# Attention projections of queries and keys as three products of rounded parts

### Which function is being tuned?

```python
def _L1_attn_ref(latents, ln_gamma, ln_beta, Wq, Wk, Wv, Wo):
    ...
    x = (latents - mu) * jax.lax.rsqrt(var + 1e-05) * ln_gamma + ln_beta
    b, s, _ = x.shape
    q = (x @ Wq).reshape(b, s, HEADS, DIM_HEAD).transpose(0, 2, 1, 3)
    k = (x @ Wk).reshape(b, s, HEADS, DIM_HEAD).transpose(0, 2, 1, 3)
    v = (x @ Wv).reshape(b, s, HEADS, DIM_HEAD).transpose(0, 2, 1, 3)
    scale = 1.0 / np.sqrt(np.sqrt(DIM_HEAD))
    scores = jnp.einsum('bhqd,bhkd->bhqk', q * scale, k * scale)
    weights = jax.nn.softmax(scores.astype(jnp.float32), axis=-1).astype(scores.dtype)
    out = jnp.einsum('bhqk,bhkd->bhqd', weights, v)
    out = out.transpose(0, 2, 1, 3).reshape(b, s, HEADS * DIM_HEAD)
    return out @ Wo
```

### What does the change do?

The products of keys and queries take three F32R products in place of one F32 product: main part of the weights with main part of the input, main with rest, rest with main. The input is split into main and rest once per batch, at the end of the input stage, by ScalarE (main, a rounding copy) and VectorE (rest, the difference). The weights of the first two pairs are split there too; those of later pairs are split in the pairs stage, by ScalarE ahead of the second chunk of a pair and by GpSimd in the middle of that chunk. The projection of values stays as it was.

```diff
...
+        w_main = ph.sbuf("w_main", [P, 2, 2, P], F32R)
+        w_rest = ph.sbuf("w_rest", [P, 2, 2, P], F32R)
+        xa_main = ph.sbuf("xa_main", [P, SEQ], F32R)
+        xa_rest = ph.sbuf("xa_rest", [P, SEQ], F32R)
         w_o = ph.sbuf("w_o", [P, 2, D])
...
-    xaT, attnT, stat, six, two, gamma, beta, psum, ident, w_qkv, w_o = (
-        m[k] for k in "xaT attnT stat six two gamma beta psum ident w_qkv w_o".split())
+    xaT, attnT, stat, six, two, gamma, beta, psum, ident, w_qkv, w_o, w_main, w_rest, xa_main, xa_rest = (
+        m[k] for k in "xaT attnT stat six two gamma beta psum ident w_qkv w_o w_main w_rest xa_main xa_rest".split())
     with Phase(nc, f"_{b}") as su:
         xa = su.sbuf("xa", [P, TILES, D])
-        loaded, step, act_step, var_ready, rstd_rough, factors, normed, normed_act, turned, turned_sb, weights = (
-            su.sem(s) for s in "loaded step act_step var_ready rstd_rough factors normed normed_act turned turned_sb weights".split())
+        loaded, step, act_step, var_ready, rstd_rough, factors, normed, normed_act, turned, turned_sb, weights, w_rounded, xa_rounded, rests = (
+            su.sem(s) for s in "loaded step act_step var_ready rstd_rough factors normed normed_act turned turned_sb weights w_rounded xa_rounded rests".split())
         with nc.Block() as block:
...
                                             ALU.mult, ALU.add).then_inc(turned_sb, 1)
-                dve.wait_ge(turned_sb, CHUNKS)
+                for pair in range(2):
+                    dve.wait_ge(w_rounded, pair + 1)
+                    nc.vector.tensor_tensor(w_rest[:, pair], w_qkv[:, pair, 0:2, :], w_main[:, pair].bitcast(F32),
+                                            ALU.subtract).then_inc(rests, 1)
+                for c in range(CHUNKS):
+                    cols = slice(c * BANK, (c + 1) * BANK)
+                    dve.wait_ge(turned_sb, c + 1)
+                    dve.wait_ge(xa_rounded, c + 1)
+                    nc.vector.tensor_tensor(xa_rest[:, cols], xaT[:, cols], xa_main[:, cols].bitcast(F32),
+                                            ALU.subtract).then_inc(rests, 1)
+                dve.wait_ge(rests, 2 + CHUNKS)
...
                 layer_norm_act(nc, act, Steps(act, act_step), xa, TILES, stat, var_ready, rstd_rough, factors, 1, normed_act)
+                act.wait_ge(weights, 128)
+                for pair in range(2):
+                    nc.scalar.copy(w_main[:, pair], w_qkv[:, pair, 0:2, :]).then_inc(w_rounded, 1)
+                for c in range(CHUNKS):
+                    cols = slice(c * BANK, (c + 1) * BANK)
+                    act.wait_ge(turned_sb, c + 1)
+                    nc.scalar.copy(xa_main[:, cols], xaT[:, cols]).then_inc(xa_rounded, 1)
+                act.wait_ge(xa_rounded, CHUNKS)
+                act.wait_ge(w_rounded, 2)
...
+WEIGHTS_SPLIT_AT = 1
...
-def project(nc, dst, w, xaT, i):
+def project(nc, dst, w, parts, xaT, i):
...
     if i < 2 * CHUNKS:
-        return nc.tensor.matmul(dst, w[:, 1 - i // CHUNKS, :], xaT[:, piece(c)], start=True, stop=True)
+        w_main, w_rest, xa_main, xa_rest = parts
+        terms = ((w_main, xa_main), (w_main, xa_rest), (w_rest, xa_main))
+        for k, (left, right) in enumerate(terms):
+            last = nc.tensor.matmul(dst, left[:, 1 - i // CHUNKS, :], right[:, piece(c)], start=(k == 0), stop=(k == len(terms) - 1))
+        return last
     for j in range(TPC):
...
         km, kr, qm, qr = (t[:, 0] for t in (k_main, k_rest, q_main, q_rest))
+        parts = (m["w_main"][:, 0], m["w_rest"][:, 0], m["xa_main"], m["xa_rest"])
         with nc.Block() as block:
...
                         pe.wait_ge(raw_ready, old - BY_V + 1)
-                    project(nc, banks(psum, i % 4), w_qkv[:, 0], xaT, i).then_inc(proj_psum, 1)
+                    project(nc, banks(psum, i % 4), w_qkv[:, 0], parts, xaT, i).then_inc(proj_psum, 1)
...
     row_shift, row_ones, quarters = (m[k] for k in "row_shift row_ones quarters".split())
-    o_raw, den_g, rec = (m[k] for k in "o_raw den_g rec".split())
+    o_raw, den_g, rec, w_main, w_rest, xa_main, xa_rest = (
+        m[k] for k in "o_raw den_g rec w_main w_rest xa_main xa_rest".split())
     GC = PAIRS * CHUNKS
...
         shift = su.sbuf("shift", [P, 2 * TPC, 2], BF16)
-        (weights, out_weight, step, max_psum, max_read, shift_ready, shift_read, s_psum, p_ready, pv_done, added_g,
+        (weights, w_rounded, w_split, out_weight, step, max_psum, max_read, shift_ready, shift_read, s_psum, p_ready, pv_done, added_g,
          o_copied, rec_rough, rec_step, rec_ready, o_ready, rounded, use_full, freed_by_vector, freed_by_scalar) = (
             su.sem(s) for s in (
-                "weights out_weight step max_psum max_read shift_ready shift_read s_psum p_ready pv_done added_g "
+                "weights w_rounded w_split out_weight step max_psum max_read shift_ready shift_read s_psum p_ready pv_done added_g "
                 "o_copied rec_rough rec_step rec_ready o_ready rounded use_full freed_by_vector freed_by_scalar").split())
...
                     else:
-                        w, = buffers(g + CHUNKS, w_qkv)
+                        w, *of_w = buffers(g + CHUNKS, w_qkv, w_main, w_rest)
+                        parts = (*of_w, xa_main, xa_rest)
                         if g >= CHUNKS and g % CHUNKS == 0 and what == 0:
                             pe.wait_ge(weights, 48 * (g // CHUNKS))
-                        last = project(nc, bank, w, xaT, projection(what, g))
+                            pe.wait_ge(w_split, g // CHUNKS)
+                        last = project(nc, bank, w, parts, xaT, projection(what, g))
                     last.then_inc(use_full, 1)
...
                         copy_outputs(i // TURNS - 1)
+                    pair, within = divmod(i, CHUNKS * TURNS)
+                    if within == WEIGHTS_SPLIT_AT * TURNS and pair < PAIRS - 2:
+                        act.wait_ge(weights, 48 * (pair + 1))
+                        nc.scalar.copy(w_main[:, pair % 2], w_qkv[:, pair % 2, 0:2, :]).then_inc(w_rounded, 1)
                     for u in range(i * TURN + LEAD_S, min((i + 1) * TURN + LEAD_S, len(units))):
...
                     n += 1
+                    pair, chunk = divmod(g, CHUNKS)
+                    if chunk == WEIGHTS_SPLIT_AT and kt == KT // 2 and pair < PAIRS - 2:
+                        pool.wait_ge(w_rounded, pair + 1)
+                        nc.gpsimd.tensor_tensor(w_rest[:, pair % 2], w_qkv[:, pair % 2, 0:2, :], w_main[:, pair % 2].bitcast(F32),
+                                                ALU.subtract).then_inc(w_split, 1)
                 pool.wait_ge(added_g, n)
             @block.vector
```

### What does the profiler show before the change?

The page is one execution under the profiler, slowest core; times in us unless marked ns, Lnnn a source line. Parts: engine busy times, 40 slices in busy tenths (PEclk is TensorE's granted clock), DMA queues, the critical chain, the costliest instruction groups (busy, mean ns, idle before and its releaser), DMA issues. The chain is left out here.

```text
span 3726.8 us, 50341 instructions
## 1 busy us (share of the span) xinstructions
PE 3364.4 (90%) x19063; PEld 1785.5 (48%) x19065; DVE 2402.4 (64%) x3711; ACT 1716.2 (46%) x2081; POOL 2753.3 (74%) x1152
## 2 busy tenths in 40 slices
PE   5775688389999999999999499999999999998898
PEld 2222233245555555555555255555555555553798
DVE  5898699766666666666664466666666666663554
ACT  3331432145455555555555245555555555554454
POOL 1783187148888888888889278888888888898233
PEclk9898798789999999999999799999999999999899
DMA  1330233110000000000000100000000000000000
GB/s 25 133 115 29 64 118 107 28 28 1 4 1 4 2 3 4 1 4 1 2 1 1 40 3 1 4 4 1 4 1 4 1 4 2 1 1 12 26 18 15
DMA packets 61404, 76.19 MB, mean 20 GB/s; under 512 B 7274, under 2 KB 48820, under 8 KB 61108
## 3 DMA queue, kind: packets, MB, share of 16 engines
q1 hardware_dynamic: 59362, 72.71, 6.1%
q10 hardware_dynamic: 1810, 0.37, 0.1%
HBM read 66.24 MB, written 6.82 MB: 20 GB/s over the span
## 5 line engine op out<-in xcount | busy, mean ns | idle before, releaser
L1384 POOL TENSOR_TENSOR den_g<-den_g,p 128x1024 f32<-128x1024 f32 x896 | 2130.4, 2378 | 275.9 <-ACT p L1351 159.7
L1436 DVE TENSOR_REDUCE quarters<-psum 128x1 f32<-128x512 f32 x1960 | 1263.1, 686 | 780.2 <-PE psum L995 728.4
L1351 ACT ACTIVATE p<-psum 128x1024 f32<-128x1024 f32 x1024 | 1024.3, 1026 | 500.9 <-PE psum L1245 468.6
L1258 PE MATMUL psum<-p,v 128*64 128x512 f32 x4096 | 932.2, 597 | 0.0
L1258 PEld LDWEIGHTS psum<-p,v 128*64 128x64 f32 x4096 | 276.7, 137 | 611.9 <-issue 474.7
L995 PE MATMUL psum<-k_main,q_main 64*128 64x512 f32 x2048 | 437.4, 422 | 13.7 <-DVE quarters L1002 11.2
L1245 PE MATMUL psum<-q_main,k_main 64*128 64x512 f32 x2048 | 435.1, 421 | 7.1 <-PEq L1132 4.9
L1245 PE MATMUL psum<-q_rest,k_main 64*128 64x512 f32 x2048 | 406.4, 392 | 0.0
L1245 PE MATMUL psum<-q_main,k_rest 64*128 64x512 f32 x2048 | 406.0, 392 | 0.0
L1245 PE MATMUL psum<-row_shift,row_ones 64*128 64x512 f32 x2048 | 404.9, 390 | 0.0
L736 POOL TENSOR_TENSOR seen<-state,c_sb 128x2048 f32<-128x2048 f32 x64 | 285.2, 4458 | 72.0 <-DVE state L683 63.2
(11 more groups left out here) (259 smaller groups left out, 3281.1 us busy)
## 6 DMA issues: line engine op xcount, KB each, us to landing
c_sb<-bc_rows SPq DMA_DIRECT2D x64, 512.0 KB, 3.5
work<-bc_rows SPq DMA_DIRECT2D x32, 512.0 KB, 4.9
resid<-in_resid SPq DMA_DIRECT2D x8, 256.0 KB, 3.7
x_mid<-resid SPq DMA_DIRECT2D x8, 256.0 KB, 2.6
xa<-x_mid SPq DMA_DIRECT2D x8, 256.0 KB, 3.6
x_tok<-x_mid SPq DMA_DIRECT2D x8, 256.0 KB, 3.8
x_mid<-x_tok SPq DMA_DIRECT2D x8, 256.0 KB, 2.7
x<-x_mid SPq DMA_DIRECT2D x8, 256.0 KB, 2.8
```

What stands on the lines that cost most here:

```text
L1258: last = nc.tensor.matmul(o_bank[hi(h), :], vv[:, kt, hi(h)], p[:, u % LIVE, h, :], start=(kt == 0), stop=(kt == KT - 1))
L1351: nc.scalar.activation(flat(p[:, u % LIVE]), s_bank(u), ACT.Exp, scale=float(DH) ** -0.5).then_inc(p_ready, 1)
L1384: nc.gpsimd.tensor_tensor(sums, first, src, ALU.add).then_inc(added_g, 1)
L1436: nc.vector.reduce_max(quarters[:, to % 2, h, n:n + 1], bank_of["max", u, h], X_AXIS).then_inc(max_read, 1)
```

### How fast was the old version?

| | |
|---|---|
| Time, median of 3 runs | 3724.13 us (3724.11 to 3726.1) |
| The profiled execution, its time / span | 3729.04 us / 3726.8 us |
| Mean granted TensorE clock | 0.952 |
| TensorE busy (PE) | 3364.4 us, 90% |
| TensorE weight loads (PEld) | 1785.5 us, 48% |
| VectorE busy (DVE) | 2402.4 us, 64% |
| ScalarE busy (ACT) | 1716.2 us, 46% |
| GpSimd busy (POOL) | 2753.3 us, 74% |
| DMA, share of 16 engines (largest queue) | 6.1% |

### What was expected?

The prediction took TensorE to bound the attention pairs. From 3724 us it took 44 for projections in the pairs and 2 for the first stage, added 7 for input and 1 for later splits: 3686, predicted as 3687 us, range 3678 to 3701.

### Faster or slower?

About level: a run takes 0.3% less time than it did.

The changed kernel takes 3715.92 us in the median (3708.91 to 3718.44), the kernel before 3724.79 us (3723.5 to 3731.58) beside it: a ratio of 0.997, 95% interval 0.996 to 0.9981. The medians lie 9 us apart, the means 11. The forecast was 3687 us, range 3678 to 3701. The way was right, the size was not.

What follows compares the result with a forecast made beforehand.

Steps and rivals of the forecast that it cites:

- TensorE bounds the stage of the pairs: Attention pairs: TensorE, busy 99.99 of 100 us, is the bound, so what it saves ends the kernel earlier.
- The saving of a projection: Key and query projections in the pairs: 0.39 us saved at each of 112, -44 us.
- four steps of a stream: Projection in the pairs: score step ahead plus three rounded products, each estimated at 0.23 us.
- changes of form: Projection in the pairs: 0.1 us added to the steps, and the saving cut from 0.42 to 0.39 for half/full rows.
- The longer input stage: End of the input stage: VectorE's differences of weights and input add about 3.5 us before the barrier, twice, +7 us.
- The first stage: The other 16 projections, where ScalarE and VectorE copy between them: an estimated -2 us.
- Later splits: Splitting later weights: about one short copy and one short GpSimd operation per pair, in GpSimd's idle time, +1 us.
- The rival that ended slower: Projections: products do not overlap, each costs 0.39 to 0.40 us, 1.2 against 1.13; about 3740 us; slower given 0.04.

### Why was the prediction right in its way and wrong in its size?

The time fell by 9 us by the medians, 11 by the means, where 37 were forecast. The main cause: three rounded products behind the score products cost 1.28 us from the last maxima product (the one just ahead of the projection, which helps to find the next maxima) to the values, the median of 112 projections, and not 1.02, because TensorE does not start them as a stream. Two holds of nearly the same length lie on the same spot. VectorE still reads maxima out of the bank that the projection takes over, and TensorE, coming from products on half of its rows to products on all rows, loads no weights ahead. Taking away VectorE's hold alone (third maxima products two score steps earlier) left 1.22 us; taking away the change of form alone (three products on 64 rows, half of each sum left out) left 1.28 us; with both away it was 1.01 us, and the stages of the pairs fell by a further 12.4 and 10.7 us, 0.21 us for each of 112 projections. The first weights began to load with the first product, within 0.01 us, wherever one of the two holds was left; with both away they began 0.23 us ahead of it.

Point by point:

- TensorE bounds the stage of the pairs, and what it saves there ends the kernel earlier: right. Each projection fell by 0.16 us in the median, a chunk has two, and the chunk fell from 40.36 to 40.06 us. GpSimd, busy 89.16 of 100 us, did not bound it: with both holds away the chunk took 39.34 us.
- The saving of a projection, 0.39 us in the sum: this is the step that failed. It was 0.16 us, and the stage of the pairs gave 18.8 us over both batches instead of 44. The sum had four steps of a stream, 0.92 us, and allowed 0.13 us for changes of form: 0.1, which no row of it shows, and 0.03, by which 0.42 became 0.39, for the change from half rows to full rows. Measured above the four steps were 0.36 us: 0.16 at the entry (0.39), 0.10 at the first product (0.34), 0.10 on the way to the values (0.33). So the change from half rows to full rows was sized at 0.03 us and costs about 0.2, and VectorE's hold was put at nothing. The entry could have been read ahead of time: in the kernel before, the maxima product at 1512.90 and the projection at 1513.29 are already 0.39 us apart. The 0.16 above a stream's step belongs to the place and not to the F32 product, and it stayed.
- The busy share was taken as the sign that TensorE is the bound, which it is; it does not tell that nothing waits. TensorE is shown busy 99.99 of 100 us with VectorE's hold and 100.00 with it gone, since a product's row of 0.40 us covers the 0.39 us to the next start. The Trainium skill says, under "Perfetto Trace Analysis" in its opening note, that busy time of products is a bad measure of how near a kernel is to the engine's limit, because they are pipelined; the trace agrees: 99.99 before and after, while the chunk fell by 0.30 us.
- The longer input stage, +7 us forecast: 6.2 us in the traces. With the splits made and the old F32 products kept, the kernel took 3732.26 us, a ratio of 1.0015 (1.0006 to 1.0025), so about 6 us.
- The first stage, -2 us forecast: -3.5 us. The size is near, in part by luck: with the splits made and the old products kept this stage was already 2.3 us shorter. Later splits, +1 us forecast: the chunk that holds one took 40.02 us, its neighbours 40.03 and 40.02, so nothing that can be seen there; with the splits alone both stages of the pairs together were 2.0 us longer.
- The rival that ended slower, each product at its full 0.39 to 0.40 us: it did not come. From start to start the three products took 0.89 us and the F32 product 1.06, and from the last maxima product to the values the longest of 112 took 1.30 us. Its price was also misread: 1.13 us is the length of the F32 product's row, and against the 1.05 us from start to start the same sum gives about 3749 us and not 3740.

The hold by the form has a rule beside it. The Trainium skill, "TensorEngine Tiling (Array Packing)", Key Properties, says: "Changing tiling mode (not just tile) drains the TensorE". The traces agree: with VectorE's hold away, a full-row projection behind half-row products had its entry at 0.33 us and its first product at 0.34 in the median, a half-row one 0.23 and 0.23, so the change costs about 0.2 us here. Two things stay open. One is the cost of the change from the projection to the values, which took 0.31 to 0.33 us in every run, half rows or full. The other is the whole time: the stages of the two traces account for 16 us, the medians for 9, and no trace shows where the other executions differ.

### What carries over to other kernels?

Price a replaced product by its starts, from the instruction ahead to the one behind, and ask of each gap whether it belongs to the product or to its place: a gap that the old product shows will most likely meet the new one. Where TensorE is shown busy all the time, look at the idle time of its weight loads and who ended it; here the bank that VectorE still read showed there, 0.32 us, and not in the busy time. Two causes on the same spot can hide each other, so a run that takes away one and moves little has not cleared it; take away both once.

### What did the runs show of the hardware that was not expected?

- A change from half rows to all rows costs TensorE about 0.2 us (0.1 at the entry, 0.1 at the first product) at a granted clock of 1.00, with no other engine to wait for: 1.22 us from the last maxima product to the values with full rows, 1.01 with half.
- Moving one maxima product by two score steps, with no work taken away, took 20 us off the kernel after and 13 us off the kernel before, by the medians, where the change itself took off 9. In the stages of the pairs it was worth 13.4 and 13.6 us, the change 18.8.
- The granted clock rose later with products on half of the rows. Busy times of the first stage, with the three products on 64 rows, then the kernel after:

```profile
765.00:775.00 10.00, 9.38 (x32) 5.90 (x31) 8.15 (x8) 3.81 (x7) 3.85 (x3) 0.50 0.02 6
```

```profile
765.00:775.00 10.00, 8.54 (x46) 5.18 (x45) 10.00 (x10) 3.78 (x7) 2.59 (x2) 1.00 0.00 0
```

TensorE was at 0.50 (1.2 GHz) there with half rows and made 32 products, at 1.00 (2.4 GHz) with full rows and made 46. Both runs with the three products on 64 rows show it, in both batches. Their first stage took 37.9 and 37.4 us in the first batch in place of 33.8, and so the stage of the pairs and not the whole time is compared for them. Each run has one trace; why the clock stayed low is not shown.
